# A recommendation tower: one embedding table selected for half of the batch and looked up for the rest, and a reordered end

**Profile.** How to read it: one execution, slowest core, us unless ns; L and a number is a source line. 1 busy time by engine, 2 the same in 40 slices (tenths; PEclk the granted TensorE clock), 3 DMA queues, 4 the chain that set the end, 5 groups by cost and what they waited for, 6 DMA issues and landing times. The chain is left out here.

```text
span 108.1 us, 3727 instructions
## 1 busy us (share of the span) xinstructions
PE 99.5 (92%) x1604; PEld 87.2 (81%) x1604; DVE 62.1 (57%) x123; ACT 68.0 (63%) x122; POOL 65.6 (61%) x76
## 2 busy tenths in 40 slices
PE   3998998999989989999899999897999869999992
PEld 3996886888869889998899988795999558985890
DVE  2397999999999999997360000894000170037022
ACT  7399779999998699743844635834843425522230
POOL 3778777776777777777777777777777740000000
PEclk9999999999999999999999999999999999999999
DMA  0798999934386993212211212221122220000000
GB/s 23 206 343 348 290 342 370 315 115 170 121 232 203 244 370 110 55 49 67 65 53 49 55 49 64 64 55 49 49 55 64 61 58 6 0 6 0 0 6 1
DMA packets 6530, 12.92 MB, mean 119 GB/s; under 512 B 2737, under 2 KB 3505, under 8 KB 6514
## 3 DMA queue, kind: packets, MB, share of 16 engines
q1 hardware_dynamic: 4338, 8.22, 22.7%
q0 software_dynamic: 2176, 4.46, 15.7%
HBM read 12.67 MB, written 0.00 MB: 117 GB/s over the span
## 5 line engine op out<-in xcount | busy, mean ns | idle before, releaser
L517 POOL DMA_INDIRECT rows_sb<-in_tbl,ids_sb x52 | 49.6, 954 | 16.8 <-issue 15.5
L678 DVE TENSOR_TENSOR onehot<-ids_all,mlp 128x1024 fp32r<-128x1024 int16 x32 | 37.8, 1210 | 14.9 <-PE mlp L907 12.1
L802 PE MATMUL picked<-onehot,hi 128*128 128x256 f32 (+1 forms) x100 | 30.1, 326 | 0.4 <-DVE onehot L678 0.2
L806 PE MATMUL picked<-onehot,lo 128*128 128x256 f32 (+1 forms) x100 | 28.9, 314 | 0.3 <-DVE lo L660 0.3
L802 PEld LDWEIGHTS picked<-onehot,hi 128*128 128x128 f32 x100 | 19.0, 190 | 2.2 <-issue 0.4
L806 PEld LDWEIGHTS picked<-onehot,lo 128*128 128x128 f32 x100 | 18.9, 189 | 1.7 <-DVE lo L660 0.6
L517 POOL DMA_INDIRECT rows_sb<-in_mixed_tables,mixed_sb x16 | 15.1, 944 | 4.9 <-issue 4.6
L575 ACT ACTIVATE onehot_act<-ids_all,minus 128x256 fp32r<-128x256 int16 (+1 forms) x32 | 15.4, 550 | 2.2 <-DMA ids_all<-in_ids_rows 2.2
L846 PE MATMUL gram<-embT 128*32 128x27 f32 x960 | 13.7, 196 | 1.9 <-issue 1.7
L846 PEld LDWEIGHTS gram<-embT 128*32 128x32 f32 x960 | 11.4, 110 | 4.5 <-issue 3.0
L531 ACT ACTIVATE hi<-raw 128x1024 fp32r<-128x1024 f32 (+2 forms) x11 | 10.7, 1005 | 1.4 <-DMA raw<-in_tbl 1.4
(11 more groups left out here) (70 smaller groups left out, 110.9 us busy)
## 6 DMA issues: line engine op xcount, KB each, us to landing
raw<-in_tbl SPq DMA_DIRECT2D x8, 512.0 KB, 4.0
raw<-in_tbl SPq DMA_DIRECT2D x2, 640.0 KB, 5.1
rows_sb<-in_tbl,ids_sb POOLq DMA_INDIRECT x52, 3.5
ids_all<-in_ids_rows SPq DMA_DIRECT2D x1, 768.0 KB, 7.6
w_sb<-in_w SPq DMA_DIRECT2D x1, 768.0 KB, 5.9
w_sb<-in_w SPq DMA_DIRECT2D x1, 512.0 KB, 7.0
ids_all<-in_ids_rows SPq DMA_DIRECT2D x2, 128.0 KB, 3.1
ids_all<-in_ids_rows SPq DMA_DIRECT2D x1, 256.0 KB, 6.6
```

Of the source, the lines that this page charges most:

```text
L517: pool.indirect_dma_start(rows_sb[:, n % ROWS_RING, x, :], None, table, bass.IndirectOffsetOnAxis(ap=rows, axis=0),).then_inc(gathered[t][ ...
L678: dve.tensor_tensor(onehot[:, r:r + 2, :].rearrange("p r (x s) -> p (r x) s", s=count), ids_all[:, k, first:first + count].unsqueeze(1).br ...
L802: pe.matmul(picked[:, u % 2, at:at + count], hi[:, table_columns(k, c, c + 1)], ones[:, x * count:(x + 1) * count], start=(c == 0), stop=F ...
L806: final = pe.matmul(picked[:, u % 2, at:at + count], lo[:, table_columns(k, c, c + 1)], ones[:, x * count:(x + 1) * count], start=False, s ...
```

**Timings so far.**

| what | value |
|---|---|
| time, median of 3 runs | 109.62 us (109.1 to 110.2) |
| profiled execution: own time, span | 110.02 us, 108.1 us |
| TensorE busy | 99.5 us (92%) |
| VectorE busy | 62.1 us (57%) |
| ScalarE busy | 68.0 us (63%) |
| GpSimd busy | 65.6 us (61%) |

**Reference program.**

```python
e = jnp.stack([tbl_0[ids[:, 0]], ..., tbl_26[ids[:, 26]]], axis=1)   # 512 x 27 x 128
dot = jnp.einsum('bnd,bmd->bnm', e, e)
z = dot.reshape(512, 27 * 27)[:, idx]        # the 351 pairs i < j
h = jnp.concatenate([z, dense_ctx], axis=1)  # 512 x 367
h = jnp.maximum(h @ W_top1 + b_top1, 0.0)    # 367 -> 512
h = jnp.maximum(h @ W_top2 + b_top2, 0.0)    # 512 -> 256
y = h @ W_top3                               # 256 -> 1
```

**Modification.** The tables are numbered in the order of selection, so that the last, table 9, is the second of the pair (8, 9).

- For tiles 0 and 1 (the first 256 samples) table 9 is no longer selected but looked up: 18 indirect DMAs for each of these tiles instead of 17, and a unit of selection with table 8 alone (4 pieces instead of 8). For tiles 2 and 3 it is selected in the pair (9, 8).
- Table 9's split into `hi` and `lo` moves to that last unit, and `lo` is taken from `hi` in SBUF, without the copy through TensorE.
- The last unit's one-hots on VectorE follow the packing of tile 0; before, they waited for layer 3 of tile 0. The second half of tile 0's layer 1 now waits until they are made.
- Layer 2 is put in the schedule in quarters. For tile 2 one quarter stands ahead of the last gram and three behind it; before, two and two.
- The six dummy matmuls are gone, and layer 3 of tile 2 runs between the first and the second features transpose of tile 3.

```diff
-SLOTS = LOOKED_UP + SELECTED
+SLOT_ORDER = [NS - 1, NS - 2, *range(NS - 2)]
+SLOTS = LOOKED_UP + [SELECTED[k] for k in SLOT_ORDER]
...
-UNITS += [((k, k + 1), h * PART, PART) for h in range(2) for k in range(FULL, NS, 2)]
+PAIRED = [(k, k + 1) for k in range(FULL, NS - 2, 2)]
+UNITS += [(tables, 0, PART) for tables in [*PAIRED, (NS - 2,)]]
+UNITS += [(tables, PART, PART) for tables in [*PAIRED, (NS - 1, NS - 2)]]
...
+COPIED_TABLES = range(1, NS - 1)
...
-LOOKUP_GROUPS = [list(range(g * NL // NG, (g + 1) * NL // NG)) for g in range(NG)]
+LOOKED_UP_SLOTS = [NL + 1, NL + 1, NL]
+LOOKUP_GROUPS = [[list(range(g * n // NG, (g + 1) * n // NG)) for g in range(NG)] for n in LOOKED_UP_SLOTS]
...
-WARM_LAST = 6
...
-UNIT_LOOKUPS = [1, 0, 1, 1, 1, 1, 2]
+UNIT_LOOKUPS = [1, 0, 1, 1, 1, 1, 1]
...
+    def layer2(t, *quarters):
+        order.extend(("layer2", t, n // 2, n % 2) for n in quarters)
...
     def make(u):
         order.append(("make", u))
-        order.append(("ready", u))
+        if u < NU - 1:
+            order.append(("ready", u))
...
-        if u + 2 <= EARLY_UNITS:
+        if u + 2 < EARLY_UNITS:
             make(u + 2)
+        elif u + 2 == EARLY_UNITS:
+            order.append(("ready", u + 2))
         transpose(UNIT_LOOKUPS[u])
+    order.append(("make", EARLY_UNITS))
     a, b, c = range(EARLY_UNITS, NU)
     select(a, 0, 2)
+    transpose()
     gram(0, 0)
...
     steps(0, ("pack",))
+    split_for(c)
     select(a, 6)
     transpose()
     select(b, 0, 6)
     steps(0, ("features",))
     select(b, 6)
+    order.append(("ready", c))
     transpose(2)
     steps(0, ("layer1", 0), ("layer1", 1))
     gram(1, 0)
-    steps(0, ("layer2", 0))
+    layer2(0, 0, 1)
     gram(1, 1)
-    steps(0, ("layer2", 1))
+    layer2(0, 2, 3)
...
     gram(3, 3)
-    steps(2, ("layer2", 0))
+    layer2(2, 0)
     gram(3, 4)
     steps(3, ("pack",))
-    steps(2, ("layer2", 1), ("layer3",))
+    layer2(2, 1, 2, 3)
     order.append(("last", LAST))
...
                     for k in range(K1):
                         act.wait_ge(last_feats_full, k + 1)
...
                         act.activation(featsT[:, k * P:(k + 1) * P], last_feats[k], ACT.Copy).then_inc(last_feats_done, 1)
+                        if k == 0:
+                            copy_result(LAST - 1)
...
             def split_lo(n):
...
-                if k == 0:
-                    dve.wait_ge(hi_done, step_of(0, first) + 1)
+                if k not in COPIED_TABLES:
+                    dve.wait_ge(hi_done, STEPS_BY[k] + step_of(k, first) + 1)
                     upper = hi[:, table_columns(k, first, last)]
...
-                    if u == NU - 1:
-                        dve.wait_ge(l3_full, 1)
...
                 elif step[0] == "layer1":
                     _, t, half = step
-                    if t == 0 and half == 0:
+                    if t == 0:
                         pe.wait_ge(w1_in, 16)
+                        if half == 1:
+                            pe.wait_ge(onehot_done, FIRST_DVE[NU])
...
-                    pe.wait_ge(lookups_read, LOOKUPS_ALL)
-                    for _ in range(WARM_LAST):
-                        pe.matmul(last_l3[0:1, :], identity[:, 0:1], identity[:, :], start=True, stop=True)
...
                     last_features(0)
+                    layer3(LAST - 1)
                     last_features(1)
```

More of the change, by code:

```diff
@@ L96 @@
 LAST_GROUPS = [(part, 0, FOURS) for part in range(PARTS - 1)] + [(PARTS - 1, 0, FOURS // 2), (PARTS - 1, FOURS // 2, FOURS)]
+IDS_AT = [sum(LOOKED_UP_SLOTS[:t]) for t in range(LAST + 1)]
+IDS_COLUMNS = IDS_AT[LAST] + NL - MIXED
 GROUPS_OF = [NG] * LAST + [1 + len(LAST_GROUPS)]
@@ L169, in lookups_of @@
     if t < LAST:
-        return LOOKUP_GROUPS[g]
+        return LOOKUP_GROUPS[t][g]
     if g == 0:
@@ L209, in make @@
         order.append(("make", u))
-        order.append(("ready", u))
+        if u < NU - 1:
+            order.append(("ready", u))
     def copies(u):
-        return [("copy", n) for n, piece in enumerate(LO_PIECES) if piece[0] and FIRST_UNIT[piece[0]] == u]
+        return [("copy", n) for n, piece in enumerate(LO_PIECES) if piece[0] in COPIED_TABLES and FIRST_UNIT[piece[0]] == u]
     make(0)
@@ L226, in schedule @@
         order.extend(ahead[2:3])
-        select(u, 4)
+        if len(UNIT_PIECES[u]) > 4:
+            select(u, 4)
         order.extend(ahead[3:])
-        if u + 2 <= EARLY_UNITS:
+        if u + 2 < EARLY_UNITS:
             make(u + 2)
+        elif u + 2 == EARLY_UNITS:
+            order.append(("ready", u + 2))
         transpose(UNIT_LOOKUPS[u])
+    order.append(("make", EARLY_UNITS))
     a, b, c = range(EARLY_UNITS, NU)
     select(a, 0, 2)
+    transpose()
     gram(0, 0)
@@ L268, in schedule @@
     gram(2, 1)
-    steps(1, ("layer2", 0))
+    layer2(1, 0, 1)
     gram(2, 2)
     transpose()
-    steps(1, ("layer2", 1))
+    layer2(1, 2, 3)
     transpose()
@@ L308, in sem @@
             return ctx.enter_context(nc.semaphore(name))
-        ids_sb = sb("ids_sb", [P, TILES, NL], INT32)
+        ids_sb = sb("ids_sb", [P, IDS_COLUMNS], INT32)
         mixed_sb = sb("mixed_sb", [P, 2, PARTS * MIXED // SIDE], INT32)
@@ L465, in load_table @@
                              ).then_inc(table_in[k % RAW_RING], 16)
-            sp.dma_start(ids_sb[:, :, :], ids).then_inc(ids_in, 16)
+            sp.dma_start(ids_sb[:, :], ids).then_inc(ids_in, 16)
             load_ids(0)
@@ L514, in _ @@
                         else:
-                            table = tables[LOOKED_UP[which]]
-                            rows = ids_sb[:, t, which:which + 1]
+                            table = tables[SLOTS[which]]
+                            at = IDS_AT[t] + which - (MIXED if t == LAST else 0)
+                            rows = ids_sb[:, at:at + 1]
                         pool.indirect_dma_start(
@@ L537, in read_selected @@
                 n = len(tables)
-                slot = NL + tables[0]
+                slot = NL + SLOT_ORDER.index(tables[0])
                 t0, t1 = first // P, (first + count) // P
                 act.activation(samples(t0, t1)[:, :, :, slot:slot + n],
-                               picked[:, u % 2, :].rearrange("p (k i s) -> p i s k", k=n, s=QUAD),
+                               picked[:, u % 2, 0:n * count].rearrange("p (k i s) -> p i s k", k=n, s=QUAD),
                                ACT.Copy).then_inc(selected_read, 1)
@@ L561, in read_lookups, with copy_result @@
                                    ACT.Copy).then_inc(lookups_read, 1)
+            def copy_result(t):
+                act.wait_ge(l3_full, t + 1)
+                act.activation(y_sb[:, t * P:(t + 1) * P], mlp[0:1, 0, 0:P], ACT.Copy).then_inc(y_done, 1)
             def onehots_act(u):
@@ L607, in _ @@
                 elif step[0] == "layer3":
-                    t = step[1]
-                    act.wait_ge(l3_full, t + 1)
-                    act.activation(y_sb[:, t * P:(t + 1) * P], mlp[0:1, 0, 0:P], ACT.Copy).then_inc(y_done, 1)
+                    copy_result(step[1])
                 elif step[0] == "last":
@@ L641, in _ @@
                 elif step[0] == "layer2":
-                    _, t, m = step
+                    _, t, m, half = step
+                    if half == 0:
+                        continue
                     if t and m == 0:
@@ L775, in _, with layer3 @@
         def _(pe):
+            def layer3(t):
+                if t == 0:
+                    pe.wait_ge(small_in, 16 * 3)
+                for k in range(K3):
+                    pe.wait_ge(h2_done, K3 * t + k + 1)
+                    last = pe.matmul(mlp[0:1, 0, 0:P], w3_sb[:, k:k + 1], h2T[:, k * P:(k + 1) * P],
+                                     start=(k == 0), stop=(k == K3 - 1))
+                last.then_inc(l3_full, 1)
             pe.wait_ge(setup, SETUP)
@@ L891, in _ @@
                 elif step[0] == "layer2":
-                    _, t, m = step
-                    if t == 0 and m == 0:
+                    _, t, m, half = step
+                    if t == 0 and m == 0 and half == 0:
                         pe.wait_ge(w2_in, 16)
-                    for k in range(K2):
+                    for k in range(half * K2 // 2, (half + 1) * K2 // 2):
                         pe.wait_ge(h1_done, K2 * t + (K2 if m else max(k + 1, 2)))
@@ L899, in _ @@
                                          h1T[:, k * P:(k + 1) * P], start=(k == 0), stop=(k == K2 - 1))
-                    last.then_inc(l2_full, 1)
+                    if half:
+                        last.then_inc(l2_full, 1)
                 elif step[0] == "layer3":
[L902 to L909, removed]
+                    layer3(step[1])
                 elif step[0] == "last":
-                    pe.wait_ge(lookups_read, LOOKUPS_ALL)
-                    for _ in range(WARM_LAST):
-                        pe.matmul(last_l3[0:1, :], identity[:, 0:1], identity[:, :], start=True, stop=True)
```

(3 more changed lines are left out.)

**Estimate beforehand.** The prediction took TensorE to bound the kernel where the change acts. From 109.6 us it took 2.0 (middle) and 1.9 (end) and added 0.5 (gathers, layer 1's wait): 106.2 us, range 105.0 to 108.0.

**After the run.** The kernel now needs 2.5% less time.

| | before | after |
|---|---|---|
| median (range) | 109.91 us (109.1 to 110.78) | 106.88 us (106.49 to 107.26) |
| ratio, 95% interval | | 0.975 [0.970, 0.980] |
| profiled execution: own time, span | 110.02 us, 108.1 us | 106.82 us, 105.0 us |
| TensorE, VectorE, ScalarE, GpSimd busy | 99.5, 62.1, 68.0, 65.6 us | 94.6, 59.8, 68.5, 68.1 us |

The account below looks back on a forecast made before the run.

Parts of the forecast that it names:

- four terms: Parts of the forecast sum: middle 2.0 us and end 1.9 us off; gathers 0.3 us and layer 1's wait 0.2 us added.
- the middle: TensorE before the end: selection matmuls save 1.9 us, table 9's copies 0.4, two added transposes cost 0.3; net 2.0 us off.
- a near tie, costing 0 to 1 us: GpSimd's queue: last gather lands at 92.6, TensorE wants it at 92.45; 0.3 us taken for it.
- In the end: After the last gram: reordered layer 2 and no dummies save 1.6 us further, layer 3 takes back 0.2; net 1.9 us.
- the wait of layer 1 for the moved one-hots: Layer 1 waits for one-hots that the change moved; charged 0.2 us.
- The way to slower: Tail: without dummies the clock falls, some 5 us of matmuls double, ending near 110.9; given little, slower overall 0.04.

**Why the prediction came out near, and which steps missed.**

The time went from 109.9 to 106.9 us. The main cause: TensorE bounded the kernel, and the change took work and waits off it, worth 5.2 us by 70 us into the kernel and 1.8 us more in the end; but two more gathers on GpSimd, which issued one each 1.25 us without a pause already, took back 2.5 us. With only those two gathers left out, and the same matmuls on TensorE, the kernel took 104.3 us where the changed one took 106.8 on the same chip. Some 1.5 us more of the lead is gone in that kernel too: its trace has 1.5 us more of stalls in the short matmuls of the grams (3.2 us) than the kernel before (1.7 us).

The forecast was 106.2 us within 105.0 to 108.0, a gain of 3.4 us from four terms. Two were mis-sized by far, in opposite directions: the middle gave 3.2 us more than forecast, and the gathers took 2.2 us more. The stalls, which are no term of it, took 1.5. That the sum came out near is luck.

- **In the middle, 2.0 us off TensorE's path, for less selection and no copies of table 9.** This missed by most: the lead reached 5.2 us, of which 0.2 stood already at 35 us. The lighter unit of selection gave 2.3 us where 1.9 was forecast: in the kernel before, TensorE went from the transposes ahead of it at 40.8 us to those behind it at 45.4; after, from 39.6 to 42.0. The two copies of table 9 through TensorE, which are gone, had been put at 0.4 us; they gave 1.0 between 35 and 41 us, where one of them also waited 0.3 us for VectorE to empty a bank. By 63 us 0.4 us of this was gone again, in part on the two added transposes (forecast: 0.3). The moved one-hots had been charged 0.2 us. They gained some 2 us, from a lead of 3.1 us at 63 us to 5.2 at 70: in the kernel before, the last selection waited for its one-hots at 69.4 us, and making them so late also delayed the packing of tile 1, so that TensorE waited for features at 73.8 and 74.4 us. That was to be seen before the change: VectorE stood idle for 12.1 us ahead of these one-hots, until layer 3 of tile 0, and the chain of waits ran over VectorE's one-hots and packing from 70.3 to 74.3 us. The forecast said that the chain runs almost wholly through TensorE, and looked only for what the new wait would cost.
- **The two added gathers as "a near tie, costing 0 to 1 us", 0.3 in the sum.** This step failed too: they cost 2.5 us. The arithmetic on the last gather was near: it was forecast to land at 92.6, and in a second execution of the changed kernel TensorE waited for it until 92.6. It failed because it tested the last gather alone, against a lead of 2.0 us. With a lead of 5.2 us TensorE ran into the queue before that, at 71, 82 and 87 us, and what it waits there is not won back. Further, the last gather started 3.1 us later than before the change, and not the 2.5 us of two more gathers: two gathers took 1.30 and 1.43 us for 0.94, beside subtractions with both operands in SBUF. Giving these one operand from PSUM brought both gathers back to 0.94 us and the kernel from 106.8 to 105.8 us.
- **In the end, 1.9 us, for the reordered layers and no dummies.** Right in mechanism and size, 1.8 us measured: 13.7 us from the last looked-up rows to the end of the span became 11.9. Putting the six dummies back cost 1.2 us by the trace and 0.8 us by the times; the rest is put down to the order of layers 2 and 3, which was not tried alone. Applied alone to the kernel before, the whole end gave a ratio of 0.989 [0.982, 0.996], less sharp than the trace.
- **0.2 us for the wait of layer 1 for the moved one-hots.** No such wait is in the trace. And undoing the move in the changed kernel did not cost the 2 us of lead: that kernel took 106.25 us, ratio 0.967 [0.963, 0.971], where the changed kernel has 0.974 [0.970, 0.979]. The lead that it gives is spent waiting for gathers, so this part of the change added nothing to the result.
- **The way to slower: without the dummies the clock falls in the tail and some 5 us of matmuls take twice as long.** It did not. From 91 us on it is at its upper level in every trace that is read here. It fell in a place that the forecast did not look at: in three of four timed executions the mean granted clock was 0.984, and in the profile it is 0.50, the lower level of 1.2 GHz, at 87 to 90 us, behind the waits for gathers. Layer 1 of tile 2 then took 3.50 us and not 2.94. The fourth execution kept the clock and was the fastest, 106.49 us against 106.82 to 107.26; in six further executions, three with each clock, the medians are 106.4 and 107.2 us. The Trainium skill (TensorE: Matmul & The Clock Gate, What's actually happening) gives the two levels as 1.2 GHz when idle and 2.4 GHz when busy; the trace agrees, with 0.50 behind the waits.

**What to carry to other kernels.**

When work moves from the bounding engine to one with a paced queue, compare each landing with the new time of its use, group by group and with the whole expected lead, not only the last one. Moving a lookup here bought some 3.3 us of TensorE lead in the middle (2.3 for the selection, 1.0 for the copies) for 2.5 us of queue, so the queue is what the next change has to shorten. Look also at what a moved step frees: here the one-hots, made earlier, gave TensorE some 2 us of lead, nearly as much as the lighter unit of selection. The dummies that were to keep the clock up stood in front of work that was ready, and cost 1.2 us; the clock stayed up in the tail without them. Whether dummies in the waits at 82 to 87 us would hold the clock up there was not tried.

**What the runs showed of the hardware.**

- **A VectorE subtraction with two SBUF operands holds up GpSimd's indirect DMA.** Beside two of them (0.68 us each) gathers took 1.30 and 1.43 us. With the second operand in PSUM, and the same duration of the subtraction, they took 0.94 and 0.95. A gather that starts 0.05 to 0.42 us behind the start of such a subtraction ended 1.50 us behind that start in all 14 cases of seven traces, the kernel before among them; beside subtractions with one operand in PSUM, 42 gathers in the same traces took 0.94 to 0.95 us. The Trainium skill (SBUF — State Buffer, Who interferes with whom) says that such an instruction contends with a GpSimd instruction that reads SBUF, and infers that `tensor_tensor` leaves the generation of DMA descriptors alone. The first fits these rows; the second does not hold for an indirect DMA here, and the measurement decides.
- **Short matmuls stall, and the profile shows no cause.** In the grams of 27 columns TensorE stood still for 0.9 us before the change, 1.4 us after it, and 1.7 us without the additional gathers, always in the last part before the features of tile 2. In a second execution of the changed kernel it was 1.1 us. The stall keeps to one place in the program: with the new schedule it comes after 124 of that part's 128 matmuls in five traces, whether gathers are late or left out, and with the old one after 107 in two. That speaks for something tied to the list of instructions, and not to data; what it is was not tried.
- **The clock fell after short waits.** The granted clock went to 0.50 (1.2 GHz) at 87 us and was back at 1.00 (2.4 GHz) by 91 us. The longest single standstill ahead of the fall was 1.4 us, after one of 1.2 us with grams between, and in another execution of the same kernel, with waits of 1.2 and 1.1 us, it did not fall.
